# Reordering three places ahead of the routed tiles: first chunk, fourth weight rounding, third adaptive product

**Profile.** How to read it: one execution, slowest core, us unless ns; L and a number is a source line. 1 busy time by engine, 2 the same in 40 slices (tenths; PEclk the granted TensorE clock), 3 DMA queues, 4 the chain that set the end, 5 groups by cost and what they waited for, 6 DMA issues and landing times.

```text
span 64.5 us, 1372 instructions
## 1 busy us (share of the span) xinstructions
PE 59.9 (93%) x369; PEld 49.3 (76%) x369; DVE 48.5 (75%) x143; ACT 41.0 (64%) x84; POOL 41.6 (64%) x87
## 2 busy tenths in 40 slices
PE   3999998999998999999999999999999999999920
PEld 3756764758854775767999999999999999869900
DVE  1349969799888987988489996729995698689540
ACT  0842899999970039436655979969969679806400
POOL 6792439789916999999803999899983504700000
PEclk9999999999999999999999999999999999999999
DMA  0798999999997000009999998999100000000054
GB/s 0 223 257 313 328 351 388 447 427 424 403 390 236 31 5 0 10 3 407 409 404 407 401 417 277 399 396 401 71 8 0 0 0 5 0 0 0 27 178 130
DMA packets 5399, 13.82 MB, mean 214 GB/s; under 512 B 648, under 2 KB 1680, under 8 KB 5136
## 3 DMA queue, kind: packets, MB, share of 16 engines
q1 hardware_dynamic: 4800, 12.53, 52.1%
q0 software_dynamic: 288, 1.05, 4.4%
q10 hardware_dynamic: 304, 0.16, 0.9%
HBM read 6.79 MB, written 0.52 MB: 113 GB/s over the span
## 4 chain that ended last, share of the span: by engine, by line
PE 71%; ACT 13%; DVE 5%; issue 4%; POOLq 2%; POOL 1%; DVEq 0%
PE Z L690 9%; PE S L774 8%; PE Y L739 8%; PE Z L694 8%; PE Y L731 8%; PE Y L734 8%; PE Z L706 8%; PE Y L636 7%; ACT Z L598 5%; ACT h_hi L592 5%; PE Z L802 3%; PE Z L811 2%; ACT w_hi L571 2%; POOLq L492 1%; DVE xT L1211 1%
## 5 line engine op out<-in xcount | busy, mean ns | idle before, releaser
L598 ACT ACTIVATE Z<-Z,cols 128x256 f32<-128x256 f32 (+2 forms) x48 | 21.0, 468 | 12.2 <-PE Z L706 12.1
L1128 DVE TENSOR_TENSOR h_lo<-Z,h_hi 128x512 fp32r<-128x512 f32 (+1 forms) x28 | 18.5, 661 | 3.4 <-ACT h_hi L592 3.1
L592 ACT ACTIVATE h_hi<-Z 128x512 fp32r<-128x512 f32 (+1 forms) x22 | 12.9, 586 | 0.7
L524 POOL TENSOR_TENSOR acc<-acc,part_sum 128x128 f32 (+1 forms) x18 | 7.9, 441 | 8.3 <-DVE part_sum L1155 6.8
L474 POOL TENSOR_TENSOR w_lo<-w,w_hi 128x512 fp32r<-128x512 f32 x9 | 11.3, 1283 | 2.0 <-DVE w_hi L864 2.0
L731 PE MATMUL Y<-h_hi,w_hi 128*128 128x512 f32 (+2 forms) x24 | 8.7, 378 | 0.0
L505 POOL CAST xg<-xs 128x256 fp32r x20 | 7.3, 405 | 1.9 <-issue 1.9
L774 PE MATMUL S<-W,wide 128*128 128x512 f32 x16 | 8.0, 599 | 0.0
L734 PE MATMUL Y<-h_hi,w_lo 128*128 128x512 f32 (+2 forms) x24 | 7.2, 317 | 0.0
L739 PE MATMUL Y<-h_lo,w_hi 128*128 128x512 f32 (+2 forms) x24 | 6.5, 326 | 0.1
L690 PE MATMUL Z<-xg,w_hi 128*128 128x256 f32 (+1 forms) x16 | 5.7, 356 | 0.2 <-POOL xg L505 0.2
(11 more groups left out here) (189 smaller groups left out, 149.7 us busy)
## 6 DMA issues: line engine op xcount, KB each, us to landing
w<-in_w SPq DMA_DIRECT2D x10, 256.0 KB, 5.7
W<-in_W SPq DMA_DIRECT2D x2, 1024.0 KB, 10.1
spare<-w_hi SPq DMA_DIRECT2D x4, 512.0 KB, 3.8
spare<-w_lo SPq DMA_DIRECT2D x4, 512.0 KB, 5.2
w_hi<-in_w POOLq DMA_DIRECT2D x2, 512.0 KB, 9.0
spare_end<-w_hi SPq DMA_DIRECT2D x2, 512.0 KB, 4.7
spare_end<-w_lo SPq DMA_DIRECT2D x2, 512.0 KB, 4.9
xT<-in_xT SPq DMA_DIRECT2D x2, 256.0 KB, 3.3
```

The lines of the kernel that those rows point to most:

```text
L592: nc.scalar.activation(h_hi[:, i % NH, h_columns(i)], Z[i % NZ][:, h_columns(i)], ACT.Copy).then_inc(hi_act, 1)
L598: nc.scalar.activation(z, z, ACT.Gelu_apprx_tanh, bias=bias).then_inc(h_ok, 1)
L1128: nc.vector.tensor_tensor(h_lo[:, s, cs], Z[i % NZ][:, cs], h_hi[:, s, cs].bitcast(F32), ALU.subtract).then_inc(lo_ok, 1)
```

**Timings so far.**

| what | value |
|---|---|
| median of 3 runs | 65.98 us (65.85 to 66.14) |
| the profiled execution's own time | 66.38 us |
| its span | 64.5 us |
| TensorE busy | 59.9 us (93%) |
| VectorE, ScalarE, GpSimd busy | 48.5, 41.0, 41.6 us |
| TensorE's waits by the view of waits | 1.1 us ahead of the first warm-up product; 0.26 us at L709, for GpSimd's low part of x's second half; 0.24 us at L690, for the gathered tokens of the first tile |
| granted TensorE clock | 9 in all 40 slices |

**Reference program.**

```python
# layer 0: x + 4 experts (top 2 of them per batch, masked by token region) + 1 shared expert
for e in range(E):
    h = gelu(context_c @ ew1[e] + eb1[e], approximate=True)
    y = h @ ew2[e] + eb2[e]
    out = out + w_be[:, e][:, None, None] * mask[e][None, :, None] * y
shared = gelu(context_c @ sw1 + sb1, approximate=True) @ sw2 + sb2
# layer 1: low-rank products whose factors come from the condition
w = gelu(layernorm(ada_emb) @ W1 + bias1) @ W2 + bias2      # "adaptive" factors a1, b1, a2, b2
mid = gelu(x @ base_down + (x @ a2) @ b2.T)                # per batch
out = x + mid @ base_up.T + (mid @ b1) @ a1.T
```

**Change tried.** Chunk 0's three first-layer products are issued together, and then chunk 1's, where the first two of each came ahead of both last ones. VectorE's rounding of the fourth weight block (`weight_hi(3)`) moves from behind the gate's maximum, ahead of chunk 2's h_lo, to behind that h_lo. The third adaptive product moves from between the first tile's two chunks to ahead of both.

```diff
--- before.py
+++ after.py
@@ -816,10 +816,8 @@
             warm_up(1)
             cond_hidden()
             warm_up(1)
-            z_first(0, 0)
-            z_first(1, 0)
-            z_last(0, 0)
-            z_last(1, 0)
+            z_product(0)
+            z_product(1)
             for i in range(2, DENSE):
                 z_product(i)
                 if i == 4:
@@ -832,8 +830,8 @@
             adaptive(0)
             adaptive(1)
             y_product(DENSE - 2)
+            adaptive(2)
             z_product(DENSE)
-            adaptive(2)
             z_product(DENSE + 1)
             adaptive(3)
             y_product(DENSE - 1)
@@ -1228,7 +1226,7 @@
             weight_hi(2)
 
             side = {0: [lambda: sum_tokens(0, 2), silu_sum, silu, pool_tokens, pool_all, pool_mean],
-                    1: [gate_scaled, gate_shifted, gate_max, lambda: weight_hi(3)], 2: [widen],
+                    1: [gate_scaled, gate_shifted, gate_max], 2: [lambda: weight_hi(3), widen],
                     3: [gate_compare, gate_order, gate_rank, own_starts, gate_chosen],
                     5: [count_batches, own_places], 6: [spare_places, choose_places, number_places],
                     7: [gate_exp_sum, gate_softmax, gate_largest, gate_norm, gate_inverse, gate_weights, gate_blocks,
```

**Effect.** Run time went up by 1.1%.

The changed kernel took 66.77 us (66.46 to 66.77), the kernel before 66.05 us beside it; the ratio is 1.0112, with an interval of 1.007 to 1.0154. It is slower by 0.72 us, where 0.9 us less was forecast. The profiled execution took 66.46 us, with a span of 64.7 us.

What follows compares the result with a forecast made beforehand. TensorE was taken to bound the kernel from the first tile to the output products. Gains of 0.2 + 0.27 + 0.4, about 0.87 us, gave a forecast of 65.15 us, from 64.85 to 65.65.

Steps and rivals of the forecast that it cites:

- the moved rounding: VectorE's fourth rounding, 12.96 to 13.29 us, delays the third h_lo; moving it closes TensorE's gap of about 0.27 us.
- The adaptive product: TensorE idles from 20.35 to 20.75 us before the first tile; the 0.86 us product fits there, gaining 0.4 us.
- The first chunk's products together: Chunk 0's last product comes sooner, ending ScalarE's 0.22 us GELU wait at 7.79 us; its chain moves some 0.2 us earlier.
- The guard about the tile-7 gather: GpSimd's gather ends at 44.63 us, used at 44.85; if it doesn't move earlier, only 0.2 to 0.3 us is gained.
- The way to slower that was named: Early product opens a TensorE bubble; adaptive product pushes the first tile behind 21 us: about 66.4 us; slower, chance 0.04.

**Why the prediction was wrong.**

**The cause.** The whole loss comes from VectorE's moved rounding of the fourth weight block, which was held by GpSimd's work: 2.14 us where it took 0.40. The changed kernel took 66.77 us against 66.05. With the rounding moved alone the kernel took 67.49 us against 65.93; with the other two parts and the rounding left in place 65.47; and with all three parts and GpSimd made to wait for the rounding before it began the low part of the third block, 65.08 us, the rounding being back at 0.40 us. The rounding copies from SBUF to SBUF. In its old place it began at 12.96 us, ahead of GpSimd's power of 8 by 4 values (13.11), when GpSimd had nothing under way. Moved behind the third h_lo, it began at 13.06 in the changed kernel, when GpSimd was in the power (from 12.62) with the low part of the third block ready behind it, and it ended 0.28 us after that low part. The fourth h_lo stood behind it, so TensorE waited 1.27 us at 16.12, and the batch numbers, which GpSimd's gather of the first tile's tokens waits for, came 0.98 us later.

The move cost 1.56 us alone and the full change only 0.72. The difference is more than the 0.46 us that the other two parts gave with the rounding in its old place. The rows offer a part of the reason, which no run tests: the later the tokens, the longer the idle stretch that an early adaptive product fills, 0.57 us with the rounding moved alone (21.43 to 22.00) against 0.40 in the kernel before. The rest stays open.

The Trainium skill, in "SBUF — State Buffer", section "SBUF: two separate sides", says that VectorE and GpSimd share a port pair by an exclusive lock, and that a float32 `tensor_copy` from SBUF to SBUF is one of VectorE's operations that need it. The traces agree: 2.14 us beside GpSimd's queued low part, 0.40 us without it. They also show that not every operation of GpSimd holds the copy: it took 0.40 us in the middle of the power.

**The step that failed: the moved rounding was put at no cost.** For the rounding the prediction counted 0.27 us, as the gap of TensorE ahead of the third h_lo's product would close. That gap did close (the product follows its forerunner by 0.24 us, 13.02 to 13.26, in the changed kernel), but one of 1.27 us opened at the fourth h_lo. The prediction took the rounding as a 0.40 us item that can stand anywhere in VectorE's order, and looked only at what it delayed, the third h_lo. It didn't lay the new place over GpSimd's timeline: in the trace of before the power and the low part of the third block run from 13.11 to about 15.5, so the new place, near 13.6, was inside them. The sign was also there: the third rounding, at 8.35, took 0.55 us and not 0.42, and ended at 8.90, 0.28 us behind a low part of GpSimd (7.33 + 1.29 = 8.62). VectorE's second and third rounding, and GpSimd's low part, before:

```profile
6.84 0.42 DVE L864 CAST w_hi<-w 128x512 fp32r<-128x512 f32 x1
8.35 0.55 DVE L864 CAST w_hi<-w 128x512 fp32r<-128x512 f32 x1 [0.38 <-DMA w<-in_w]
...
7.33 1.29 POOL L474 TENSOR_TENSOR w_lo<-w,w_hi 128x512 fp32r<-128x512 f32 x1 [2.02 <-DVE w_hi L864]
```

**The gain it was after was real.** The third h_lo did come sooner, and with GpSimd held back the move was worth about 0.39 us by the medians over the kernel without it (65.08 against 65.47), where 0.27 was forecast. In the rows it is the forecast gap: with the rounding in its old place the third h_lo's product waits from 13.31 to 13.58, with the rounding moved and GpSimd held back it doesn't wait. The rest of the 0.39 is not explained by these runs. That 65.08 lies near the forecast of 65.15 doesn't confirm the forecast's sum, as its term for the first chunk wasn't seen in the medians.

**The adaptive product: right.** Moved into TensorE's idle stretch ahead of the first tile, it was forecast to gain 0.4 us; alone it gave 0.47 us (65.46 against 65.93).

**The first chunk's products together: not seen in the medians.** They were forecast at 0.2 us, as ScalarE's first GELU waited 0.22 us for chunk 0's last product. With them and the adaptive product the kernel took 65.47 us, with the adaptive product alone 65.46. The profiled executions differ (65.23 against 65.58), so a small gain isn't excluded either. The wait that it was to remove isn't steady: the GELU stands behind a table load of ScalarE, which in the run with the rounding moved alone, with the old order of products, ended at 7.57 as in the trace of before, and there the GELU followed at once, at 7.59 and not 7.79:

```profile
6.29 1.28 ACT L598 ACT_TABLE_LOAD   x1
7.59 0.66 ACT L598 ACTIVATE Z<-Z,cols 128x512 f32<-128x512 f32 x1
```

**The guard about the tile-7 gather** wasn't needed. The prediction allowed for only 0.2 to 0.3 us of gain if GpSimd's gather of the tokens for tile 7, which ended at 44.63 us, didn't come sooner. It did: it ended at 43.62 in the run with GpSimd held back, and without the held rounding the medians gained 0.46 to 0.85 us.

**The way to slower that was named** (a bubble ahead of the early product, tiles slipping behind the adaptive one) isn't what happened: the changed kernel without the moved rounding is faster than before. The early product does wait about 0.1 us for the low weights, and chunk 1 starts later (7.07 against 6.89), but chunk 2 starts no later (7.76 against 7.82).

The two traces differ less than the medians (64.5 against 64.7 us of span). The trace of before is 0.33 us above its median and that of the change 0.31 below; their first microseconds also differ, as told in the last section.

**What to carry to other kernels.**

Before moving a VectorE copy from SBUF to SBUF, lay its new place over GpSimd's timeline, and look at what GpSimd has ready next, not only at what it is running: here a copy of 0.4 us took 2.1. Rows of the same operation with unequal durations are the sign to look for. If the place is right for the rest, one wait on GpSimd's side can be worth more than giving it up: here 65.08 us with it, 65.47 with the copy put back.

**What the runs showed of the hardware that was not expected.**

**The hold begins before the recorded start of GpSimd's instruction.** In the run with the moved rounding alone, the rounding started at 13.34 and would have ended at 13.74, ahead of the low part's recorded start at 13.91; it was held to 15.47. In the run where GpSimd waited, it started at 13.35 inside the same power and took 0.40 us. So the 8x4 power doesn't hold it, and the low part that is ready behind the power does. The power in turn took 1.14 us in the three traces in which the copy was under way at its start, and 1.03 in the other three. Whether GpSimd takes the port when it takes up the next instruction, or its recorded start is late, these runs don't tell.

**The end of a held rounding is set by GpSimd, not by its own start.** The third rounding, in VectorE's timeline of the kernel with the rounding put back, in that with the adaptive product alone, and in that with the rounding moved alone, each beside GpSimd's low part that ran to 8.62 or 8.63:

```profile
8.10 0.81 DVE L862 CAST w_hi<-w 128x512 fp32r<-128x512 f32 x1
```

```profile
8.03 0.88 DVE L864 CAST w_hi<-w 128x512 fp32r<-128x512 f32 x1
```

```profile
8.68 0.42 DVE L864 CAST w_hi<-w 128x512 fp32r<-128x512 f32 x1
```

The first two end at 8.91, whenever they started; the third started behind GpSimd's end and took 0.42 us. VectorE's h_lo, which reads one operand from PSUM, isn't held: in the changed kernel the one at 15.39 took 0.68 us beside GpSimd's low parts (from 15.28), and 0.67 us at 12.46, ahead of them.

**The first microseconds differ from run to run.** ScalarE's second table load began between 5.99 and 6.30 us, as the product ahead of it ended sooner or later; the warm-up product at 4.54 took 0.80 us in the trace of before and 0.54 in that of the change, both at a granted clock of 1.00 in that stretch. This is ahead of all that was changed, and it moved the first GELU by 0.3 us in some traces. What sets it these runs don't tell.
